# Selective-scan block: preparation placed earlier, sums at a distance of three steps, one more product on VectorE

### What does this kernel compute?

```python
x_in, z = split(h @ in_proj_w.T)                    # 256 channels each
u = silu(causal_conv(x_in))
dt_raw, B, C = split(u @ x_proj_w.T)
delta = softplus(dt_raw @ dt_proj_w.T + dt_proj_b)
def step(h, inp):                                   # over the 512 tokens
    h = exp(delta_t[:, :, None] * A) * h + (delta_t * u_t)[:, :, None] * B_t[:, None, :]
    return h, sum(h * C_t[:, None, :], axis=-1)     # y_t: h times C, summed over 16 states
out = ((y + u * D_skip) * silu(z)) @ out_proj_w.T
x = x + ga * out
x = x + gb * expert(layernorm(x) * (1 + cb) + sb)   # the expert of the largest probability
```

### Which lines change?

Three things change. The pieces that prepare chunk i + 1 get earlier parts, and the layer norm's scaling of its input moves from part 2.5 to part 14 of the turn before. The sums run three steps behind the scans and no longer two, and the copies of y out of PSUM move by a step with them. The product of h and C of step 9 is made by DVE right behind its scan in every chunk (it was POOL's; steps 11, 13 and 15 of the last chunk were DVE's already). POOL's scatters of the routed rows are spread over steps 5 to 9 (before 5 to 8), and SyncE stores B's diagonals right behind the rows of C.

```diff
-LAG = 2
+LAG = 3
-PREPARE = ([(4.5, f"xT{b}") for b in range(CH_B)]
-           + [(5.5 + h / 2, f"in{h}{b}") for h in range(HALVES) for b in range(CH_B)]
-           + [(7.5 + h / 2, f"conv{h}{b}") for h in range(HALVES) for b in range(CH_B)]
-           + [(8.5 + h / 2, f"z{h}{b}") for h in range(HALVES) for b in range(CH_B)]
-           + [(9.5, f"proj{b}") for b in range(CH_B)]
-           + [(10.5, f"bT{b}") for b in range(CH_B)]
-           + [(11 + 3 * h, f"dt{h}{b}") for h in range(HALVES) for b in range(CH_B)]
+PREPARE = ([(0.5, f"xT{b}") for b in range(CH_B)]
+           + [(1.5 + h / 2, f"in{h}{b}") for h in range(HALVES) for b in range(CH_B)]
+           + [(4 + h / 2, f"conv{h}{b}") for h in range(HALVES) for b in range(CH_B)]
+           + [(5.5 + h / 2, f"z{h}{b}") for h in range(HALVES) for b in range(CH_B)]
+           + [(7, f"proj{b}") for b in range(CH_B)]
+           + [(8.5 + 2 * h, f"dt{h}{b}") for h in range(HALVES) for b in range(CH_B)]
+           + [(9.5, f"bT{b}") for b in range(CH_B)]
            + [(15, f"du0{b}") for b in range(CH_B)])
-SCAN = [(6, f"du1{b}") for b in range(CH_B)] + [(12.5, f"yT0{b}") for b in range(CH_B)]
+SCAN = [(6.5, f"du1{b}") for b in range(CH_B)] + [(12.5, f"yT0{b}") for b in range(CH_B)]
-          + [(6.5 + b / 2, f"xb{b}") for b in range(CH_B)]
+          + [(7.5 + b / 2, f"xb{b}") for b in range(CH_B)]
-SCATTER_STEP = (5, 6, 6, 7, 7, 8, 8, 8)
+SCATTER_STEP = (5, 6, 7, 7, 8, 8, 9, 9)
+EVERY_HC = 9
...
         def by_vector(i, k):
-            return isinstance(i, int) and i == CHUNKS - 1 and k in LAST_HC
+            return k == EVERY_HC or isinstance(i, int) and i == CHUNKS - 1 and k in LAST_HC
...
                 if prepare:
                     store_c_rows(i + 1)
+                    store_diagonals(i + 1)
...
                 if prepare:
-                    store_diagonals(i + 1)
                     sp.wait_ge(s_crows, 16 * (i + 2))
...
+                    if scan and k == EVERY_HC:
+                        pool.engine_nop().then_inc(s_hc, 2)
...
             # ACT
             def early_part(j, k):
-                if k == 9.5:
+                if k == 8:
                     inverse_std(j, mv, s_mv, s_lnv, s_rstd)
+                if k == 14:
+                    normalise(j, x_sb, x_sb, mv, shift, s_shift, s_xn)
             def prepare_part(j, k, banks):
-                if k == 2.5:
-                    normalise(j, x_sb, x_sb, mv, shift, s_shift, s_xn)
-                if k == 4.5:            # hT out of xT
+                if k == 0.5:
-                if k in (5.5, 6):       # xin out of in
+                if k in (1.5, 2):
-                if k == 8:              # u out of conv, zs out of z
+                if k == 4.5:            # u out of conv
+                if k == 5.5:            # zs out of z
-                if k == 9.5:            # proj
+                if k == 7:
-                if k == 10.5:           # bT
+                if k == 9.5:
-                if k in (11, 14):       # v_dt out of dt
+                if k in (8.5, 10.5):
-                if k == 11.5:
+                if k == 9:
                     log1p_exp(j, 0)
-                if k == 13.5:
+                if k == 12:
                     high_part(j, 0)
...
-                    if part in (1.5, 2) and finish:
-                        copy_y(i - 1, 1, int(part == 2))
+                    if part in (2.5, 3) and finish:
+                        copy_y(i - 1, 1, int(part == 3))
...
-                    if part in (9.5, 10) and scan:
-                        copy_y(i, 0, int(part == 10))
+                    if part in (10.5, 11) and scan:
+                        copy_y(i, 0, int(part == 11))
...
             # DVE: log1p, softplus, product, low_part of half 0
-                if k == 12.5:
+                if k == 10:
                     log1p(j, 0)
-                if k == 13:
+                if k == 10.5:
                     softplus(j, 0)
-                if k == 13.5:
+                if k == 11:
                     product(j, 0)
-                if k == 14.5:
+                if k == 12.5:
                     low_part(j, 0)
...
                 if by_vector(i, k):
                     hk = h[:, k % H_RING, :, t0]
                     dve.wait_ge(s_scan, 2 * step + b + 1)
-                    dve.wait_ge(s_c[k % PAIRS], 16 * CHUNKS)
-                    dve.tensor_tensor(hk, hk, c_rep[:, k % PAIRS, :, t0], ALU.mult).then_inc(s_last_hc, 1)
+                    dve.wait_ge(s_c[k % PAIRS], 16 * (i + 1))
+                    dve.tensor_tensor(hk, hk, c_rep[:, k % PAIRS, :, t0], ALU.mult).then_inc(
+                        s_every_hc if k == EVERY_HC else s_last_hc, 1)
```

More of the change, by code:

```diff
@@ L266, in adaln_block @@
         s_hc = sem("s_hc")
-        s_last_hc = sem("s_last_hc")
+        s_last_hc, s_every_hc = sem("s_last_hc"), sem("s_every_hc")
         s_sum = sem("s_sum")
@@ L325, in hc_done @@
         def hc_done(i, k, b):
-            before = sum(by_vector(i, n) for n in range(k))
+            if k == EVERY_HC:
+                return s_every_hc, 2 * i + b + 1
+            before = sum(by_vector(i, n) and n != EVERY_HC for n in range(k))
             return (s_last_hc, 2 * before + b + 1) if by_vector(i, k) else (s_hc, 2 * (i * STEPS + k - before) + b + 1)
@@ L472, in turn @@
                     if prepare:
-                        sp.wait_ge(s_hc, 2 * (i * STEPS + PAIRS + pair + 1))
+                        if PAIRS + pair == EVERY_HC:
+                            sp.wait_ge(s_every_hc, 2 * (i + 1))
+                        else:
+                            sp.wait_ge(s_hc, 2 * (i * STEPS + PAIRS + pair + 1))
                         spread_c(i + 1, pair)
@@ L706, in prepare_part @@
                                        bias=mod_cols[:, 0, at]).then_inc(s_hT, 1)
-                if k in (5.5, 6):
-                    half = int(2 * (k - 5.5))
+                if k in (1.5, 2):
+                    half = int(2 * (k - 1.5))
                     for b in range(CH_B):
@@ L745, in prepare_part @@
                         last.then_inc(s_bT, 1)
-                if k in (11, 14):
-                    half = int(k == 14)
+                if k in (8.5, 10.5):
+                    half = int(k == 10.5)
                     if not known(j, 1):
@@ L765, in half1_part @@
                     high_part(j, 1)
-                if k == 6:
+                if k == 6.5:
                     copy_duT(j, 1, banks)
@@ L783, in finish_part @@
                         act.activation(gated_out[:, b, :], src, ACT.Identity, scale=mod_cols[:, 4, at]).then_inc(s_ga, 1)
-                if k in (6.5, 7):
-                    b = int(k == 7)
+                if k in (7.5, 8):
+                    b = int(k == 8)
                     src = take(banks, f"xb{b}").rearrange("p (q d) -> p q d", d=D)
@@ L806, in soften @@
                 act.activation(probs[:, :, :], probs[:, :, :], ACT.Exp).then_inc(s_exp, 1)
-            early_part(0, 9.5)
+            early_part(0, 8)
+            early_part(0, 14)
             for part in PARTS:
@@ L811, in _ @@
                 if part == 8:
-                    early_part(1, 9.5)
-                if part == 13.5:
+                    early_part(1, 8)
+                if part == 11:
+                    early_part(1, 14)
+                if part == 12:
                     exps(0, 0)
@@ L832, in turn @@
                         soften(i - 1)
+                    if prepare and part == 0.5:
+                        prepare_part(i + 1, part, banks)
                     if scan:
@@ L836, in turn @@
                         early_part(i + 2, part)
-                        prepare_part(i + 1, part, banks)
-                    if part in (9.5, 10) and scan:
-                        copy_y(i, 0, int(part == 10))
+                        if part != 0.5:
+                            prepare_part(i + 1, part, banks)
+                    if part in (10.5, 11) and scan:
+                        copy_y(i, 0, int(part == 11))
             turns(act, turn)
@@ L954, in early_part @@
             def early_part(j, k):
-                if k == 8.5:
+                if k == 7:
                     dve.wait_ge(s_x, 16 * (j + 1))
                     moments(j, x_sb, stat, mv, s_stat, s_mv)
-                if k == 11.5:
+                if k == 9:
                     shifts(j, mv, shift, s_rstd, s_shift)
             def prepare_part(j, k):
-                if k == 12.5:
-                    log1p(j, 0)
-                if k == 13:
-                    softplus(j, 0)
-                if k == 13.5:
-                    product(j, 0)
-                if k == 14.5:
+                if k == 10:
+                    log1p(j, 0)
+                if k == 10.5:
+                    softplus(j, 0)
+                if k == 11:
+                    product(j, 0)
+                if k == 12.5:
                     low_part(j, 0)
@@ L989, in finish_part @@
             def finish_part(f, k, banks):
```

(16 more changed lines are left out.)

### What does the profiler show before the change?

The page is one execution under the profiler, slowest core; times in us unless marked ns, Lnnn a source line. Parts: engine busy times, 40 slices in busy tenths (PEclk is TensorE's granted clock), DMA queues, the critical chain, the costliest instruction groups (busy, mean ns, idle before and its releaser), DMA issues.

```text
span 1078.2 us, 21344 instructions
## 1 busy us (share of the span) xinstructions
PE 748.8 (69%) x6936; PEld 644.5 (60%) x6966; DVE 895.0 (83%) x1317; ACT 668.2 (62%) x958; POOL 741.6 (69%) x410
## 2 busy tenths in 40 slices
PE   3356767777677667767776877586767653799995
PEld 1145656566556555556665666465656542799995
DVE  2689899977987898899879888988899964588885
ACT  4575868876686767776867686779656331243431
POOL 2056799766896788778867886888689443166665
PEclk9758899988998998899879988998899895799998
DMA  2540086039414931591178117912871528454542
GB/s 65 204 110 21 4 205 156 3 66 233 104 60 71 248 90 52 128 252 34 45 171 208 41 49 163 205 57 53 183 168 52 164 81 251 106 140 128 136 132 64
DMA packets 95694, 126.73 MB, mean 118 GB/s; under 512 B 18128, under 2 KB 72736, under 8 KB 95648
## 3 DMA queue, kind: packets, MB, share of 16 engines
q1 hardware_dynamic: 88672, 108.00, 41.7%
q0 software_dynamic: 6400, 17.34, 4.6%
q10 hardware_dynamic: 576, 0.79, 0.3%
HBM read 95.10 MB, written 26.80 MB: 113 GB/s over the span
## 4 chain that ended last, share of the span: by engine, by line
PE 21%; DVE 19%; issue 14%; ACT 13%; POOL 3%; SPq 2%; DMA 2%; DVEq 1%; ACTq 1%; POOLq 0%
DVE h L1072 14%; PE y L1367 5%; ACT decay L640 5%; PE y L1454 3%; PE drive L1347 3%; PE drive L1441 3%; DMA decay<-sorted_d 1%; POOL sorted_d L557 1%; ACT h L661 1%; POOL h L585 1%; PE side L1298 1%; SPq L493 1%; PE side L1326 1%; PE side L1232 1%; ACT bT L742 1%
## 5 line engine op out<-in xcount | busy, mean ns | idle before, releaser
L585 POOL TENSOR_TENSOR h<-h,c_rep 128x1024 f32<-128x1024 f32 x250 | 581.8, 2333 | 222.4 <-DVE h L1072 218.0
L1072 DVE TENSOR_TENSOR_SCAN h<-decay,drive 128x512 f32<-128x512 f32 x512 | 587.6, 1201 | 70.7 <-PE drive L1347 64.6
L640 ACT ACTIVATE decay<-dt,a_neg 128x1024 f32<-128x1024 bf16 x256 | 278.6, 1145 | 119.9 <-DVE h L1072 119.8
L1367 PE MATMUL y<-ident_f,h 128*128 128x128 f32 x2048 | 301.0, 296 | 35.8 <-ACT y_sb L774 32.1
L1367 PEld LDWEIGHTS y<-ident_f,h 128*128 128x128 f32 x2048 | 249.2, 155 | 39.2 <-ACT y_sb L774 22.2
L1347 PE MATMUL drive<-diag,duT 128*128 128x128 bf16 x2048 | 173.9, 234 | 121.8 <-DVE h L1072 121.1
L1347 PEld LDWEIGHTS drive<-diag,duT 128*128 128x128 bf16 x2048 | 140.0, 106 | 164.1 <-DVE h L1072 119.8
L601 POOL DMA_INDIRECT out<-h2T,ids x72 | 90.1, 1251 | 67.8 <-DVE h2T L1173 51.0
L858 ACT ACTIVATE uz<-drive 128x512 f32<-128x512 f32 x72 | 43.0, 598 | 85.7 <-PE drive L1441 84.5
L1441 PE MATMUL drive<-decay,c_rep 128*128 128x128 f32 x576 | 70.0, 282 | 0.7 <-ACT decay L849 0.7
L1441 PEld LDWEIGHTS drive<-decay,c_rep 128*128 128x128 f32 x576 | 68.4, 198 | 1.1 <-ACT decay L849 1.1
(11 more groups left out here) (161 smaller groups left out, 867.9 us busy)
## 6 DMA issues: line engine op xcount, KB each, us to landing
c_rep<-c_rows_d SPq DMA_DIRECT2D x64, 512.0 KB, 12.2
diag<-diag_d SPq DMA_DIRECT2D x112, 256.0 KB, 13.1
decay<-sorted_d SPq DMA_DIRECT2D x72, 128.0 KB
decay<-sorted_d SPq DMA_DIRECT2D x72, 64.5 KB
x_sb<-x_in SPq DMA_DIRECT2D x9, 512.0 KB, 3.5
diag_d<-h SPq DMA_DIRECT2D x16, 256.0 KB, 12.0
x<-x_in SPq DMA_DIRECT2D x8, 512.0 KB, 15.9
h<-x SPq DMA_DIRECT2D x7, 512.0 KB, 4.0
```

Source lines behind the costliest of these rows:

```text
L585: pool.tensor_tensor(hk, hk, c_rep[:, pair, :, b * SEQ:(b + 1) * SEQ], ALU.mult).then_inc(s_hc, 1)
L640: last = act.activation(decay[:, DECAY_SLOT[k], s, :], dt[:, half, :], ACT.Exp, scale=a_neg[:, half, 2 * pair + s:2 * pair + s + 1])
L1072: last = dve.tensor_tensor_scan(h[:, k % H_RING, s, t0], decay[:, DECAY_SLOT[k], s, t0], pairs[:, :, s], 0.0, ALU.mult, ALU.add)
L1367: last = pe.matmul(y[:, b, q * P:(q + 1) * P], h[:, k % H_RING, s, t0:t0 + P], ident_f[:, :], start=first and q == 0, stop=final and q == ...
```

### How fast was the old version?

| what | value |
|---|---|
| time, median of 3 runs | 1079.9 us (1075.67 to 1083.47) |
| the profiled execution: its time, its span | 1079.97 us, 1078.2 us |
| DVE busy | 895.0 us, 83% of the span |
| PE busy | 748.8 us, 69% |
| POOL busy | 741.6 us, 69% |
| ACT busy | 668.2 us, 62% |
| DVE scans, L1072, 512 of them | 587.6 us busy, 1201 ns each |
| POOL products, L585, 250 of them | 581.8 us busy, 2333 ns each |
| of the stretch 500 to 600 us, busy: DVE, POOL, ACT, PE | 85.1, 78.3, 73.3, 69.9 us |
| mean granted clock of TensorE | 0.898 of full speed |

### What was predicted before the run?

The prediction took DVE to bound the kernel from about 110 to 840 us. It summed 1080 + 20 (added products) - 40 (removed waits) = 1060 us, with a range of 1034 to 1086 us.

### What happened to the run time?

Slower: a run takes 0.53% more time than it did.

| kernel | median | range | runs |
|---|---|---|---|
| before | 1078.93 us | 1075.67 to 1083.47 us | 14 |
| changed | 1085.07 us | 1080.02 to 1090.65 us | 14 |

The ratio is 1.0053 with a 95% interval of 1.0038 to 1.0068: the changed kernel is slower by half a per cent, about 6 us. The forecast was 1060 us, within 1034 to 1086 us. The time lies inside that range, by 0.9 us at its slow end, but the forecast was a gain.

What follows compares the result with a forecast made beforehand.

Steps and rivals of the forecast that it cites:

- Two products a chunk cost 20 us on the engine that bounds: On DVE, in each of eight chunks: two added products of 1.225 us, 20 us more in all, called certain.
- The moved pieces take away half of DVE's waits, 40 us: In seven preparing turns: moving most preparation into the first half removes half of DVE's about 80 us of waits, 40 us.
- Sums three steps behind no longer hold PE up when POOL is late: Behind the scans: later sums stop holding PE up when scatters slow POOL; no separate size given.
- The case for slower: ACT's queue crowds at parts 8.5 to 11, DVE's waits stay near 80 us, products on top: 1100 us; chance 0.13.

### Why was the prediction wrong?

**Main cause.** The changed kernel is 0.5% slower because it makes ACT load its function tables four times a turn instead of twice. With the silus of u and z at different parts, a decay's exponential lies between them. The added loads (14 of 1283 ns, 18 us in all) stand in the short queue between the copy of the output projection's result and z's copy, for which PE holds its next drive and DVE its next scan. With silu(z) left out the changed kernel took 1048.37 us with two loads a turn, one of them placed in a wait of ACT, and 1083.31 us with four at their places; PE's wait for z's copy from 76 to 780 us was 3.2 us in the one and 20.7 us in the other. Without the added loads the rest of the change is 31 us faster than the kernel before; with them all of it is lost.

**"Two products a chunk cost 20 us on the engine that bounds": failed, and called certain.** The products put alone into the kernel before changed nothing (1076.08 us, ratio 0.9981, 0.9952 to 1.0011), and taking them out of the changed kernel gave 1084.7 us (1.0040 against 1.0053), also nothing. The two have different reasons. In the kernel before DVE was the busiest engine, but it waited 59.8 us for drives from 76 to 780 us; with the products in, it waited 41.8 us and was busy 17.4 us longer. The new work sat at step 9, just ahead of a wait of 2.79 us for the drive that PE held back for the copy of y, and 0.15 us of that wait was left. In the changed kernel that wait is elsewhere, and POOL pays the products back: with them on POOL again, DVE waited 16.5 us for POOL's scatters, where it had not waited at all, and two of its operations took 22.2 us longer.

**"The moved pieces take away half of DVE's waits, 40 us": failed in the changed kernel, and was the right size without the added loads.** From 76 to 780 us DVE's three longest entries were 59.8 + 9.7 + 3.0 = 72.5 us before and 59.7 + 4.7 + 3.3 = 67.7 us after. Without the added loads (and without silu(z)) its four longest were 26.7 + 4.9 + 3.0 + 2.3 = 36.9 us. Half is what the change removes where the loads are not added; the loads put it back. The forecast did not count them, though the diff showed it: the function of ACT that made all eight silus at part 8 became two, with a half-numbered part, and so a decay, between them. A second stall also came with the new places, the convolution's wait of 3.37 us for the bank that the gate reads. It stayed in the fast run too and is not part of the 35 us.

**"Sums three steps behind no longer hold PE up when POOL is late": the sign held, the mechanism failed.** The sums alone, three steps behind in the kernel before, took 1071.59 us, ratio 0.9924 (0.9905 to 0.9944). But from 76 to 780 us PE had never waited for a product of POOL, and its wait for the copy of y stayed at 30.5 us. What vanished was DVE's wait of 9.7 us for ACT's logarithm, and 7.1 us of its waits for drives.

**The case for slower (ACT's queue only moves its crowd, DVE's waits stay, the products come on top, 1100 us) had the right engine.** DVE's waits for drives did stay, 46.2 us for 46.5 us from 300 to 800 us. But it placed the crowd at parts 8.5 to 11. It was at 5.5, and made of table loads, not of more activations. And the products did not come on top.

The Trainium skill, in "ScalarE: Activation LUTs" under "Table sets: the hidden batching unit", says to batch activations by table set, because a change of set costs a load. The two loads for one exponential between silus are what that rule warns of, and the pair of runs 35 us apart bears it out. The run with all silus in one piece again, which follows the rule too, took 1078.54 us, ratio 1.0028 (1.0000 to 1.0057). By itself the rule did not give the gain: one piece of 9.75 us held up PE instead.

What stays open is how the 35 us divide. The queue ahead of z's copy is 2.84 us shorter and the load behind it (1.28 us) is gone, 7 x 4.12 = 29 us over the turns, if all of it lies on the path. The rest may come from TensorE's granted clock, 0.90 against 0.93 from 76 to 780 us: PE is busy 752.4 us in the execution with four loads and 739.0 us in the one with two. No run separated the two, nor the two loads fewer from the one that was moved into a wait. The gain itself was only measured with silu(z) left out; no run had two loads a turn, short pieces and silu(z) together. The product was also not tried in the fast arrangement, where DVE has less idle time to hide it in.

### What carries over to other kernels?

When pieces of ScalarE's work are moved, write down the order of its functions after the move and count the changes of table set. Each load counts at the place in the queue where it stands; the one put into a wait of ACT here still left 1.26 us of that wait behind it. Before work that is put on the busiest engine is priced at its full length, look at whether that engine waits just behind that spot, and what the engine that is relieved was late with. And when a regrouping brings no gain, look for the wait that took its place before giving up the idea: here 31 us of gain over the kernel before, measured with silu(z) left out, lay under 35 us of loss.

### What did the runs show that was not expected?

- A table load cost 1.28 us of ACT's time, but two fewer in a turn (and a third out of the way) brought 35 / 7 = 5 us a turn. Over seven turns, from the first softplus of half 1 to the last, it was 800.48 - 76.78 = 723.7 us in the changed kernel with four loads, and 765.94 - 77.16 = 688.8 us in the run with two.
- The load took 1283 ns in each of the 32, which the Trainium skill, "ScalarE: Activation LUTs", "What ACT_TABLE_LOAD costs", also gives. That section adds a drain of about 1380 ns for a total near 2.66 us. Here the copy ended at 507.09 us and the decay behind the load began at 508.40 us, 1.31 us in all, so no such drain shows between these instructions.
- Put alone into the kernel before, 20 us of DVE work, 2% of the time, on the busiest engine (83% of the span) cost nothing that 10 runs could measure.
- Work taken off POOL made other work of DVE shorter. In the changed kernel the copy of the row numbers takes 164 ns and DVE waits for none of POOL's scatters; with 16 products back on POOL that copy takes 1838 ns and DVE waits 16.5 us.
